# GpSimd waits for the rows of the preceding slot ahead of every second slot's gathers

**Trace summary.** The page is one execution under the profiler, slowest core; times in us unless marked ns, Lnnn a source line. Parts: engine busy times, 40 slices in busy tenths (PEclk is TensorE's granted clock), DMA queues, the critical chain, the costliest instruction groups (busy, mean ns, idle before and its releaser), DMA issues.

```text
span 12939.9 us, 217125 instructions
## 1 busy us (share of the span) xinstructions
PE 8498.5 (66%) x63586; PEld 7266.8 (56%) x63586; DVE 6149.8 (48%) x13020; ACT 2633.0 (20%) x6078; POOL 6080.9 (47%) x6411
## 2 busy tenths in 40 slices
PE   3454454444444445439999976677777777777778
PEld 3333333333333333328999975566666666666667
DVE  6555555556555665552012223444444444444445
ACT  2333333333333333320000001111111111111110
POOL 3555555555555555550000035555555555555553
PEclk8666666666666666669999975677767666766667
DMA  3444444444444444448999952333333333333346
GB/s 95 141 140 139 136 135 138 140 139 125 140 139 137 136 136 140 140 139 319 360 347 378 378 201 52 86 107 111 111 109 111 110 109 111 110 110 110 110 112 194
DMA packets 1111610, 1998.90 MB, mean 154 GB/s; under 512 B 424418, under 2 KB 833696, under 8 KB 1062577
## 3 DMA queue, kind: packets, MB, share of 16 engines
q1 hardware_dynamic: 879006, 1667.53, 38.3%
q0 software_dynamic: 205584, 317.44, 10.7%
q10 hardware_dynamic: 26626, 9.63, 0.3%
HBM read 1557.17 MB, written 436.69 MB: 154 GB/s over the span
## 4 chain that ended last, share of the span: by engine, by line
PE 36%; another core or an unknown queue 23%; issue 21%; DVE 13%; DVEq 3%; ACT 1%; DMA 1%; ACTq 0%; POOL 0%; SPq 0%; POOLq 0%
PE ps L2328 12%; PE ps L2492 4%; PE ps L2514 4%; PE ps L2206 4%; PE ps L2436 4%; DVE oh_hot L1432 3%; DVE oh L1311 2%; PE ps L2166 2%; PE ps L2178 2%; PE ps L2186 2%; DVE big L1427 1%; DVE l_part L1921 1%; PE ps L2195 1%; DVE big L1889 1%
## 5 line engine op out<-in xcount | busy, mean ns | idle before, releaser
L758 POOL DMA_INDIRECT rows<-q_table,idx x3125 | 2953.9, 945 | 2562.0 <-ACT idx L910 1596.0
L835 POOL DMA_INDIRECT rows<-r_table,idx x3128 | 2966.0, 948 | 2227.8 <-ACT idx L866 1312.6
L926 ACT CAST xh<-ps 128x784 f32 (+1 forms) x1568 | 1301.1, 830 | 3095.5 <-remote 1963.1
L2492 PE MATMUL ps<-act,oh 128*128 128x128 f32 x6256 | 1409.0, 385 | 733.6 <-issue 345.9
L1728 DVE TENSOR_TENSOR act<-ps,rows 128x512 f32<-128x512 f32 x782 | 539.1, 689 | 2759.8 <-remote 2241.8
L2492 PEld LDWEIGHTS ps<-act,oh 128*128 128x128 f32 x6256 | 1175.5, 276 | 918.7 <-issue 496.5
L2195 PE MATMUL ps<-ident,big 128*128 128x128 f32 x1564 | 471.1, 401 | 1856.4 <-issue 1855.0
L2328 PE MATMUL ps<-big,ring 128*128 128x192 bf16 x18144 | 1581.9, 246 | 12.8 <-DMA ring<-adjacency 12.3
L2328 PEld LDWEIGHTS ps<-big,ring 128*128 128x128 bf16 x18144 | 1549.5, 98 | 22.9 <-DMA ring<-adjacency 13.0
L2436 PE MATMUL ps<-w_e,ea 32*128 32x128 f32 x6256 | 1314.8, 356 | 269.2 <-issue 260.2
L2514 PE MATMUL ps<-big 128*128 (+1 forms) x8764 | 1260.6, 310 | 298.4 <-issue 275.9
(11 more groups left out here) (276 smaller groups left out, 8252.3 us busy)
## 6 DMA issues: line engine op xcount, KB each, us to landing
ring<-adjacency SPq DMA_DIRECT2D x202, 1792.0 KB
big<-adjacency SPq DMA_DIRECT2D x626, 448.0 KB, 7.8
ring<-adjacency SPq DMA_DIRECT2D x188, 1344.0 KB
adjacency<-xh SPq DMA_DIRECT2D x196, 896.0 KB
adjacency<-xh SPq DMA_DIRECT2D x196, 672.0 KB
rel_row<-edge_rel SPq DMA_DIRECT2D x391, 256.0 KB
scan_table<-big SPq DMA_DIRECT2D x391, 256.0 KB
big<-p_table SPq DMA_DIRECT2D x1564, 48.0 KB
```

The source lines that it names most:

```text
L758: nc.gpsimd.indirect_dma_start(out=rows0[:, s, k, :], out_offset=None, in_=q_table, in_offset=bass.IndirectOffsetOnAxis(idx[:, s, k:k + 1] ...
L835: nc.gpsimd.indirect_dma_start(out=rows[:, s, k, :], out_offset=None, in_=r_table, in_offset=bass.IndirectOffsetOnAxis(idx[:, s, k:k + 1], ...
L926: nc.scalar.copy(adj_out[:, bass.ds(b % 2, 1), :, at:at + HALF_G * GROUP].rearrange("p o h (g j) -> p g (o h) j", j=GROUP), built[:, :, 0: ...
L2492: ins = mm(ps[:, 4 + s % 2, 0:HID], L2E["oh"][:, s, k, :], L2E["act"][:, s, k, :], start=k == 0, stop=k == SLOT - 1)
```

**Starting point.**

- timed, median of 3 runs: 10000.79 us (10000.32 to 10006.38)
- span of the profiled execution: 12939.9 us
- TensorE busy: 8498.5 us (66%)
- VectorE busy: 6149.8 us (48%)
- GpSimd busy: 6080.9 us (47%)
- ScalarE busy: 2633.0 us (20%)
- gathers of the first loop (L758): 3125, 945 ns each
- gathers of the second loop (L835): 3128, 948 ns each

**Computes.**

```python
# L0: message of an edge, maximum over the edges of a node
h0 = relu(concat([h[dst], h[src] - h[dst]]) @ W1 + b1) @ W2 + b2
x = x + where(isfinite(m := segment_max(h0, dst)), m, 0)
# L1: two SAGE convolutions, each a segment mean of h[src]
# L2: message from the node row and 32 edge attributes, mean over the edges of a node
h2 = relu(concat([h[src], edge_attr]) @ W1 + b1) @ W2 + b2
g = concat([h, scatter_mean(h2, dst)])
x = x + relu(g @ W3 + b3) @ W4 + b4
# L3: x = x + segment_sum(h[src], dst)
```

**Modification.** In both edge loops GpSimd waits, ahead of the gathers of slots 0, 2, 4, ... of a turn, until the four gathers of the preceding slot have landed (each adds 16 to its slot's semaphore). The turns that are written out, with an integer for the turn's number, have no such wait; the second loop's first turn is therefore taken out of the loop. At slot 0 the preceding slot is the last one of the turn before.

```diff
--- before.py
+++ after.py
@@ -752,6 +752,8 @@
 
             def rows_of(b, s, count=SLOT):
                 pool.wait_ge(S("l0_idx"), b * DEPTH + (s + 1))
+                if s % 2 == 0 and not isinstance(b, int):
+                    pool.wait_ge(S(f"l0_rows{(s - 1) % DEPTH}"), (b if s else b - 1) * (16 * SLOT) + 16 * SLOT)
                 if not isinstance(b, int):
                     pool.sem_inc(S("pool_begun"), 1)
                 for k in range(count):
@@ -830,6 +832,8 @@
                                                  ).then_inc(S(f"l0_max{c % 2}"), 16)
             def even_gathers(i, s):
                 pool.wait_ge(S("l2_idx"), i * SLOTS + (s + 1))
+                if s % 2 == 0 and not isinstance(i, int):
+                    pool.wait_ge(S(f"l2_rows{(s - 1) % SLOTS}"), (i if s else i - 1) * (16 * SLOT) + 16 * SLOT)
                 pool.sem_inc(S("pool_begun"), 1)
                 for k in range(SLOT):
                     nc.gpsimd.indirect_dma_start(
@@ -840,7 +844,9 @@
                 pool.wait_ge(S("adj_used"), 2 * 2 * BLOCKS)
                 nc.gpsimd.memset(big[:, ACC_WORDS:(BLOCKS + 1) * HID], 0.0).then_inc(S("l2_cleared"), 1)
                 pool.wait_ge(S("r_ready"), 3)
-                with pool.Fori(0, EVEN // SLOTS) as i:
+                for s in range(SLOTS):
+                    even_gathers(0, s)
+                with pool.Fori(1, EVEN // SLOTS) as i:
                     for s in range(SLOTS):
                         even_gathers(i, s)
                 for s in range(EVEN % SLOTS):
```

**Predicted.** The prediction took GpSimd's own issue of gathers to bound both loops; 775 added waits at net 1.8 us make 1400 us on top of 10001 us, so 11400 us, with 10700 to 12200 us as the range.

**Outcome.** Run time went up by 18.5%.

The kernel after the change takes 11855.03 us (median of 3 runs, 11852.11 to 11859.5) against 10000.79 us before: ratio 1.1849, 95% interval 1.1828 to 1.187, or 1854 us more. The profiled execution of the kernel before was a disturbed one (12939.9 us at a granted clock of 0.72): 13 further executions took 10019 to 10029 us at 0.81, and of ten executions of the first kernel of the experiments one took 14530 us at 0.42 and nine took 10030 to 10042 us. So the idle times of the trace before are not compared with those of after one for one; an undisturbed trace of a kernel that issues at the pace of before comes with the first experiment.

The account below looks back on a forecast made before the run.

Parts of the forecast that it names:

- Bound by GpSimd's issue, with no slack: Both edge loops: a timed slot takes 4.94 us, four gathers 5.0 us of GpSimd, so its issue binds with little slack.
- Why the times and the trace before differed: Kernel before: the profiled execution is 2940 us longer than timed ones, put down to the profiler, with the loops carrying it.
- The price of a wait: Ahead of every second slot in both loops: each added wait for landing costs GpSimd net some 1.8 us.
- the credit for the loop's turn: Loop turns: 1 to 1.5 us hides behind them in one wait of four (first loop) and one of two (second).
- The allowance for other traffic: Added waits in both loops: some tenths of a microsecond for a wait, for other traffic.
- the count of 775: Both loops: the change adds about 775 waits, 387 in the first and 388 in the second.
- The way to the other side: Both loops: added waits fall into or replace GpSimd's existing stalls; 9700 to 10000 us; chance of faster by over 0.2%: 0.12.

Follow-up runs that it names:

- the first kernel of the experiments: Against the kernel after, each added wait in both loops is for the slot two back instead of the slot just issued; 10033.82 us, ratio 1.0012 to the kernel before.

**Why the prediction was right, and the two steps of it that were not.**

**The main cause.** GpSimd issues the gathers one after another, 1.25 us from start to start, four to a slot, and this sets the pace of both loops: undisturbed, a slot takes 5.03 us and four gathers take 5.0 us. The change makes GpSimd stand still 772 times until the gather that it has just issued has landed. With the change the idle time in front of gathers is 3791 us; with the same waits set on the slot before the preceding one it is 1961 us, and the kernel took 10033.8 us against 10023.7 us for the kernel before. The 1830 us less of idle time match the 1822 us by which the two profiled spans differ.

**Bound by GpSimd's issue, with no slack: right.** The prediction drew 4.94 us for a slot from the timed 10001 us, less some 2270 us outside the loops. Outside them the undisturbed traces have some 2160 us (180 before, 1854 between, 130 behind), which gives the measured 5.0 us. With about 2.2 us of other work put on GpSimd ahead of every second slot, and no added wait for rows, the kernel took 11752.8 us: the same loss by another way. With the wait in the first loop alone it took 10970.3 us, half of the loss.

**Why the times and the trace before differed: wrong.** The prediction put the 2940 us between them down to the profiler. It is not that: the profiled kernel after spans 11852.9 us and is timed at 11855.0 us, and the kernel before took 10019 to 10029 us in 13 further executions. The trace that was read was a disturbed execution, at a granted clock of 0.72 where the 13 others had 0.81. The pace of 4.94 us for a slot came out near the measured one because it was worked out from the timed median and held against GpSimd's 1.25 us for a gather, which is the same in both traces, and not from the idle times.

**The price of a wait: right in kind, 1.8 us where 2.40 us was measured.** The prediction read the landing as 1.6 us past the end of the gather; it is 1.53 us. It allowed 0.5 us for GpSimd to resume; 0.80 us pass from the landing to the next gather, but the usual gap of 0.30 us is part of them. Around a plain wait two gathers start 3.27 us apart in place of 1.25 us, which is 2.02 us lost.

The step that failed is the credit for the loop's turn. The prediction let 1 to 1.5 us of the waiting hide behind it in one wait of four in the first loop and one of two in the second, which is some 360 us in all by its own numbers. Nothing hid: around a wait at the turn two gathers start 3.25 us apart on average in the first loop and 3.43 us in the second, and around a wait two slots later 3.27 and 3.40 us.

The allowance for other traffic, some tenths of a microsecond for a wait, missed where that traffic falls. Around the wait in the middle of a turn of the first loop two gathers start 4.76 us apart; there SyncE's stores of adjacency blocks keep the DMA engines busy to 99%, against 15 to 26% at the other three waits. That is 1.5 us more, 96 times, or some 144 us. That the stores delay the landing is inferred from these shares and was not tried alone. The gather behind a released one also starts late, 0.13 us on average.

A wait cost 2.47 us in the first loop and some 2.3 us in the second, and 2.41 us when it was put ahead of every slot. There were 772 waits; the count of 775 was three too high.

The Trainium skill, DMA: Bandwidth & Descriptors, section "Anatomy of one DMA — SWDGE (gpsimd) path", gives a fixed time of about 2.0 us to a DMA issued by GpSimd, most of it completion. The measured 2.47 us from the start of a gather to its landing, 1.53 us of it past its end, is a little longer.

**The way to the other side: fell.** It was that the kernel already stalls about every second slot, so that the waits fall into those stalls. The stalls belonged to the disturbed execution. With the waits set on the slot before the preceding one, no wait put down to rows or to the index copy is longer than 0.3 us in the first loop. With the wait in the first loop alone, the second loop has no added wait, and GpSimd there is idle for 0.31 us ahead of a gather on average. There is nothing for the added waits to fall into.

**What disturbed the trace before: open.** In it the rows of the second loop's fourth slot were used 18.6 us after its last gather had ended, against 1.6 us for the first slot. No run shows what made them late.

**What to carry to other kernels.**

A wait of the engine that sets the pace costs the full distance from the event to its next instruction, less the gap that was there anyway: here 1.53 us to land and 0.80 us to resume, less 0.30 us, and some 1.5 us more where large stores fill the DMA engines as the rows should land. Waiting for the slot two back also limits the gathers in flight, to three slots in place of two, and cost 10 us in place of 1854 us. Before a trace is read for its stalls, its span is held against the timed runs; where they differ by 29%, the time of one instruction can be used and the idle times can't.

**What was not expected of the hardware.**

GpSimd's loop turn takes no measurable time. While gathers run back to back, the gap before a gather is 0.31 us on average, the turns among them; where a wait at the turn is met late, it costs as much as one inside the turn (3.25 against 3.27 us from start to start). The landing of a small gather, on the other hand, depends on what else moves: around the one wait of a turn that meets DMA engines busy to 99%, the distance is 4.76 us; that the two are cause and effect was not tried alone. Where GpSimd does not wait for the newest rows, no such delay reaches it: with the waits one slot further back the distance is 1.25 us at the same place.

With 2.23 us of iota ahead of every second slot in place of the waits the kernel took 1729 us more than its 10023.7 us; the waits of 2.40 us cost 1854 us. Two quite different uses of GpSimd have the same price for a microsecond.
